# Ids and head parameters as rows, FFN weights transposed by DMA, loads in order of use, constant products on TensorE

## The chip, the cores and the metric

One Trainium2 chip, all 8 cores. Each core computes one of the 8 sequences with its own copy of the program and the same weights; the cores exchange nothing. The metric is the device time in microseconds (us) of the slowest core.

## What is computed

A sequence of 128 tokens and 512 channels per core (fp32). Cut to what matters:

```python
# 1 conditioning: base projection + LoRA of the 2 best of 8 experts per token
logits = x @ Wr.T + 5 * one_hot(lang_id)          # 8 experts
gates  = softmax(top2(logits)) spread over the 8 experts
h = x @ W.T + 2 * sum_e gates[e] * (x @ A[e].T) @ B[e].T
# 2 Mamba-2 mixer: 128 heads of 64, 8 B/C groups of 128 states
gate, hBC, dt = split(h @ in_proj_w.T)            # 8192, 8192 + 2048, 128
hBC = silu(causal_conv4(hBC) + conv_b)
dt  = softplus(dt + dt_bias);  a = -exp(A_log) * dt
y   = (C B^T * exp(segsum(a))) @ (hs * dt) + D * hs
y   = group_rms(y * silu(gate)) * norm_weight
x   = x + y @ out_proj_w.T
# 3 labelled LoRA, then an int8-quantised FFN (512 -> 1376 -> 512)
z = x @ W2.T + 0.5 * (x @ lora_A[label]) @ lora_B.T
q, s = quant_rows(rms(z) * rms_w);  Wq, ws = quant_rows(W)   # max |.| / 127, round
h = silu(q @ Wgq.T * s * wsg) * (q @ Wuq.T * s * wsu)
x = x + quant_rows(h) @ Wdq.T * ...
```

## The kernel before

The five engines run programs written out by hand, with semaphores. Channels lie on partitions, the 128 tokens along the free axis.

**Head.** `xT`, the router `crt`, the LoRA `cat`, the conditioning weights `cwt` (1 MB, in two halves by output columns), `cbt` and the dt weights `wdt` are loaded by SyncE. TensorE makes the logits (L938), the low rank product (L942), the base product of four output tiles (L952) and adds the gated LoRA (L956). VectorE makes the top-2 gates in some 21 small steps (L654 to L679), each waiting for the one before. The language id (`idi`), the label (`lab_i`) and the two head parameters (`hpar`) are loaded as columns: one 4-byte element on each of 128 partitions.

**dt and segments.** `dt` goes through ScalarE, GpSimd and VectorE; GpSimd splits the result into three bf16 `parts` [128 heads, 3, 128]. SyncE stores them to `seg_rows` in HBM (L331), waits, and loads them back as `rows` (L336), so that TensorE can spread the row of a head over 128 partitions by a product with a column of `pick` (`spread`, L992: eight heads, eight products of 128 columns, into the two banks `psS`).

**B/C stage.** The input projection is 36 loads of 1 MB (`wq`, 6 slots, `load_w(i)`; slot i % 6 is free when projection i - 6 is done). Projections 0 to 3 are the B/C channels (NBC = 4), 4 and 5 the first two hs quads, 6 gate quad 0, then hs and gate in turn (`hs_index`, `gate_index`). `project_conv` writes psH[c % 2] and waits for the taps of c - 2. For each quad c ScalarE makes `conv_in`, VectorE twelve tap steps (`taps`, L701), ScalarE silu (`conv_act`).

**Loop over 16 quads q (NQ).** TensorE: hs transposes of q (L1014), projection of hs quad q + 2 (L962), `spread(q + 1)`, scan product of q (L1023), square sum in even q (L1029), projection of gate q + 1, output product of q - 1 (L1051, `wo`, 4 slots), then `turn_raw`. VectorE: X, raw scales, mask products, taps, scans, y and xg. ScalarE: exp, silu, norm scaling, squares, and copies out of psS.

**FFN weights** are quantised in 15 units: 11 of gate/up (two 128x512 blocks, `w_gate_up`), 4 of down (128x1408, `w_down`). A unit is loaded by SyncE into `raw` (2 slots), VectorE makes its row scales (`raw_scales`, L766 to L770), GpSimd rounds it (`round_raw`) and keeps it as bf16 in `q_raw` (`keep_raw`, 2 slots), TensorE transposes it in blocks of 128 into the psS banks (`turn_raw`, L1002: eight transposes, for a down unit eleven), ScalarE copies it to `guT` or `wdT` (`keep_turned`). `spread` waits for these copies, as they share the banks. Unit 0 (`PRE_UNITS`) goes ahead of the loop.

**SyncE's queue** holds all loads in one order: after w5 it waits for `parts` (`dt_pool`), stores the segments, loads `acc` and wo(0), waits for the stores, loads the rows, w6, w7 and the LoRA weights, and then, for each q, raw unit q + 1, w(2q + 8), w(2q + 9), wo(q + 1). DMAs in this queue are issued in that order.

**Tail.** After the last output product: label LoRA, norm, FFN products, with `keep_clock` products on constants (L1125) in two places.

## Time and profile before

| | us |
|---|---|
| median of the runs | 289.2 |
| lowest run | 288.55 |
| the profiled execution, whole | 287.55 |
| its span, slowest core (core 3) | 285.8 |
| spans of the 8 cores | 279.7 to 285.8 |

| engine | busy us | share of the span |
|---|---|---|
| TensorE (PE) | 267.5 | 94% |
| weight loads (PEld) | 217.9 | 76% |
| VectorE (DVE) | 214.0 | 75% |
| ScalarE (ACT) | 147.9 | 52% |
| GpSimd (POOL) | 79.0 | 28% |

The span runs from the first to the last instruction of one core in one profiled execution; the whole execution is 1.75 us longer. Busy time says how much an engine worked, not whether it set the end; that is for the chain of waits and the timelines. 70.06 MB are moved, 69.33 MB of them read from HBM.

### The profile page before, as it was taken

The page shows a single profiled execution, that of the slowest core. Times are in us where ns is not written, and L with a number is a line of the kernel's source. Part 1 is how long each engine was busy: PE and PEld are TensorE (multiplying, and loading weights), DVE is VectorE, ACT ScalarE, POOL GpSimd, SP SyncE. Part 2 cuts the span into 40 slices and gives each one's busy share as a digit, 9 for nine tenths or more (in the row PEclk, how much of TensorE's full clock was granted, in tenths as well). Part 3 has the DMA queues.
Part 4 walks back from the last instruction along what each step waited for, and adds up shares of the span by engine and source line. Part 5 has one row for each costly group of instructions (what it writes and reads, how often), then busy time and mean ns, then how long its engine had stood idle before and what let it go on. Part 6 is the DMA issues. An engine that isn't in the chain of part 4 may idle for free.

```text
span 285.8 us, 5488 instructions; the slowest of 8 cores (279.7 to 285.8 us)
## 1 busy us (share of the span) xinstructions
PE 267.5 (94%) x2082; PEld 217.9 (76%) x2082; DVE 214.0 (75%) x538; ACT 147.9 (52%) x292; POOL 79.0 (28%) x122
## 2 busy tenths in 40 slices
PE   4798897995999999999999999999999999999995
PEld 4698896995797979797878878797979796745444
DVE  2437879566889959895988698699959898732584
ACT  1065448285287473737555665548383838451131
POOL 1023300364070550415050405331550322100140
PEclk9999998999999999999999999999999999999999
DMA  5899939999999999999999795988594220404201
GB/s 139 250 331 316 347 122 281 316 319 342 336 350 345 336 335 349 336 313 327 344 321 350 239 355 176 376 225 328 176 371 140 63 122 2 147 2 139 101 1 37
DMA packets 14705, 70.06 MB, mean 245 GB/s; under 512 B 3357, under 2 KB 4791, under 8 KB 7767
## 3 DMA queue, kind: packets, MB, share of 16 engines
q1 hardware_dynamic: 14679, 69.71, 72.8%
q8 instruction: 16, 0.26, 0.4%
q14 instruction: 10, 0.08, 0.1%
HBM read 69.33 MB, written 0.37 MB: 244 GB/s over the span
## 4 chain that ended last, share of the span: by engine, by line
PE 73%; DMA 14%; DVE 4%; SPq 4%; POOL 2%; issue 1%; ACT 1%; DVEq 0%; POOLq 0%
PE psG L962 18%; PE psO L1051 17%; PE psH L962 15%; DMA raw<-w_gate_up 7%; PE psY L1023 5%; DMA seg_rows<-parts 4%; DMA cwt<-cond_wt 3%; PE psS L992 3%; PE psH L1051 2%; PE psS L1002 2%; PE psT L1014 2%; PE psH L952 1%; SPq L288 1%; PE psH L1192 1%; PE psT L1029 1%
## 5 line engine op out<-in xcount | busy, mean ns | idle before, releaser
L962 PE MATMUL psH<-hT,wq 128*128 128x128 f32 x640 | 75.1, 276 | 2.4 <-DVE cv L701 2.0
L962 PEld LDWEIGHTS psH<-hT,wq 128*128 128x128 f32 x640 | 73.0, 192 | 3.0 <-DVE cv L701 2.4
L701 DVE SCALAR_TENSOR_TENSOR cv<-psH,cw,cv 128x127 f32<-128x127 f32 (+2 forms) x240 | 63.0, 336 | 4.3 <-ACT cv L495 4.3
L962 PE MATMUL psG<-hT,wq 128*128 128x128 f32 x512 | 62.9, 282 | 2.1 <-DMA wq<-in_w 2.1
L962 PEld LDWEIGHTS psG<-hT,wq 128*128 128x128 f32 x512 | 60.0, 196 | 3.7 <-DMA wq<-in_w 2.2
L495 ACT ACTIVATE cv<-psH,cb,cw 128x128 f32<-128x128 f32 x80 | 30.1, 456 | 45.8 <-PE psH L962 45.6
L1051 PE MATMUL psO<-wo,xn 128*128 128x512 f32 x112 | 50.6, 593 | 0.0
L386 POOL TENSOR_TENSOR sq<-sq 128x256 f32<-128x256 f32 x15 | 11.7, 781 | 116.5 <-ACT sq L532 116.5
L716 DVE TENSOR_TENSOR_SCAN LM<-psS,keep_gt 128x512 f32<-128x512 f32 x32 | 37.2, 1202 | 0.0
L1051 PEld LDWEIGHTS psO<-wo,xn 128*128 128x128 f32 x112 | 20.1, 190 | 19.8 <-issue 15.7
L526 ACT ACTIVATE xn<-xg,ncol 128x128 f32<-128x128 f32 x64 | 20.4, 388 | 26.3 <-DVE xg L740 26.3
L728 DVE TENSOR_TENSOR X<-psT,dts 128x512 f32<-128x512 f32 x16 | 11.0, 689 | 23.7 <-PE psT L1014 23.7
L519 ACT ACTIVATE LM<-LM 128x512 f32<-128x512 f32 x32 | 19.2, 626 | 14.8 <-DVE LM L716 14.7
L434 POOL TENSOR_SCALAR raw<-raw,finv 128x512 f32<-128x512 f32 (+1 forms) x26 | 22.6, 880 | 11.5 <-DVE finv L770 11.5
L766 DVE TENSOR_REDUCE fmax<-raw 128x2 f32<-128x1024 f32 (+1 forms) x15 | 19.8, 1320 | 7.8 <-DMA raw<-w_gate_up 7.8
L724 DVE TENSOR_TENSOR LM<-LM,G 128x512 f32<-128x512 f32 x32 | 24.0, 792 | 0.8 <-ACT LM L519 0.8
L1023 PE MATMUL psY<-LM,X 128*64 128x128 f32 x256 | 17.5, 279 | 3.0 <-DVE X L728 3.0
L734 DVE SCALAR_TENSOR_TENSOR y<-hs,dcol,psY 128x128 f32<-128x128 f32 x64 | 17.5, 333 | 1.3 <-PE psY L1023 1.3
L1023 PEld LDWEIGHTS psY<-LM,X 128*64 128x64 f32 x256 | 13.6, 136 | 5.4 <-DVE X L728 3.9
L443 POOL TENSOR_SCALAR q_raw<-raw 128x1024 bf16<-128x1024 f32 (+1 forms) x15 | 16.9, 1130 | 1.3
L507 ACT ACTIVATE hs<-cv 128x512 f32<-128x512 f32 x20 | 12.7, 634 | 6.1 <-DVE cv L701 6.0
L1002 PEld LDWEIGHTS psS<-ident_b,q_raw 128*128 128x128 bf16 x132 | 8.6, 98 | 6.9 <-issue 6.8
(212 smaller groups left out, 276.7 us busy)
## 6 DMA issues: line engine op xcount, KB each, us to landing
wq<-in_w SPq DMA_DIRECT2D x36, 1024.0 KB, 14.1
wo<-out_w SPq DMA_DIRECT2D x16, 1024.0 KB, 11.2
raw<-w_gate_up SPq DMA_DIRECT2D x11, 512.0 KB, 13.6
raw<-w_down SPq DMA_DIRECT2D x4, 704.0 KB, 6.7
gu_s<-ws_dram SPq DMA_DIRECT2D x1, 1408.0 KB, 6.1
cwt<-cond_wt SPq DMA_DIRECT2D x2, 512.0 KB, 7.7
c2wt<-cond_wt SPq DMA_DIRECT2D x1, 1024.0 KB, 4.7
lat<-lora_at SPq DMA_DIRECT2D x1, 320.0 KB, 10.6
```

Source lines behind the costliest of these rows:

```text
L434: last = nc.gpsimd.tensor_scalar(part, part, finv[:, u % 2, i:i + 1], ROUND, ALU.mult, ALU.add)
L495: last = A(cv[c % 2][:, i, :], psH[c % 2][:, i * P:(i + 1) * P], ACT.Identity, bias=cb[:, n:n + 1], scale=cw[:, n, PAD:PAD + 1])
L519: A(part, part, ACT.Exp).then_inc(exp_done, 1)
L526: A(xn[q % 2][:, i, :], xg[q % 2][:, i, :], ACT.Copy, scale=ncol[:, QT * q + i:QT * q + i + 1]).then_inc(xn_done, 1)
L701: V.scalar_tensor_tensor(cv[c % 2][:, i, back_:SEQ], psH[c % 2][:, i * P:i * P + SEQ - back_], cw[:, QT * c + i, k:k + 1], cv[c % 2][:, i, ...
L716: V.tensor_tensor_scan(LM[q % 2][:, half * QH // 2:(half + 1) * QH // 2, :].rearrange("p h t -> p (h t)"), psS[half][:], keep_gt[:].rearra ...
L724: V.tensor_tensor(LM[q % 2][:, heads, :], LM[q % 2][:, heads, :], G[:, heads, :], ALU.mult).then_inc(m_done, 1)
L734: V.scalar_tensor_tensor(y2[:, i, :], hs[(NBC + q) % 2][:, i, :], dcol[:, QT * q + i:QT * q + i + 1], psY[:, i * P:(i + 1) * P], ALU.mult, ...
L766: V.tensor_reduce(fmax[:, 0:n], data, AX.X, ALU.max, apply_absolute_value=True).then_inc(raw_stats, 1)
L962: last = M(ps[:, t * P:(t + 1) * P], wq[i % W_SLOTS][:, k, t * P:(t + 1) * P], hT[:, k, :], start=k == 0, stop=k == KT - 1)
L1023: last = M(psY[HP * (h % 2):HP * (h % 2 + 1), h // 2 * P:(h // 2 + 1) * P], X[q % 2][:, h, :], LM[q % 2][:, h, :], start=True, stop=True)
L1051: last = M(out_bank(q)[:], xn[q % 2][:, i, :], wo[q % WO_SLOTS][:, i, :], start=q % 2 == 0 and i == 0, stop=q % 2 == 1 and i == QT - 1)
```

## The change

- Language id and label become one element each; VectorE makes one-hot rows of them, and TensorE adds the id row to the logits and spreads the label row by products with ones. `dt_bias` and `A_log` are loaded as two rows (`hrow`) and turned into columns by a TensorE transpose; ScalarE copies them out. These small loads and `crt` are issued by ScalarE.
- The top-2 gates take fewer steps (`V.max`), and the LoRA scale of 2 moves into ScalarE's copy `lows`.
- `cwt` is loaded and used in halves of the contraction rows, ahead of `cat`; the low rank product comes behind the base product.
- TensorE runs 20 products on constants (`keep_awake`, 128x256 bf16) ahead of the logits and 18 behind them.
- The segment store and the three row loads are issued by GpSimd; the store is one DMA. `seg_rows` is laid out by head, `rows` holds eight heads of one q in a partition row, and `spread` is two products of 512 columns.
- FFN units are transposed by DMAs of SyncE from `q_raw` straight into `guT` and `wdT`; `turn_raw` on TensorE and `keep_turned` on ScalarE are gone. `raw` has 3 slots.
- SyncE's order: no waits for the segments; `dcol` and `ncol` behind w4, raw unit 0 behind w3, `acc` in iteration 1, the LoRA weights in iteration 3, `select_lora` on GpSimd in iteration 6. VectorE makes unit 0's scales behind the taps of c = 2, and waits for `acc` in iteration 3.

```diff
+WARM_START, WARM_LOAD = 20, 18
 WARM_NORM, WARM_ROUND = 12, 16
...
+RAW_SLOTS = 3
...
-
-
-def parts_before(u):
-
-    return min(u, N_GU) + 2 * max(u - N_GU, 0)
-
-
-def parts_of(u):
-    return parts_before(u + 1) - parts_before(u)
...
-        raw, in_raw = region_of(lambda: [sb(f"raw{i}", [P, FP], F32) for i in range(2)])
+        raw, in_raw = region_of(lambda: [sb(f"raw{i}", [P, FP], F32) for i in range(RAW_SLOTS)])
...
-        idi = sb("idi", [P, 1], I32)
+        idi = sb("idi", [1, 1], I32)
...
 
-        seg_rows = nc.dram_tensor("seg_rows", [PARTS, NH, SEQ], BF16).ap()
...
-        def turned_into(u, part):
-
-            if u < N_GU:
-                return guT[:, :, GU_UNIT * P * u:GU_UNIT * P * (u + 1)]
-            return wdT[:, TURN * part:min(TURN * (part + 1), FT), (u - N_GU) * P:(u - N_GU + 1) * P]
-
-        turn_bank = lambda part: psS[part][:].bitcast(BF16)
+        def turns_of(u):
+
+            return GU_UNIT if u < N_GU else 1
+
+        def turns_before(u):
+
+            return 16 * sum(turns_of(v) for v in range(u % 2, u, 2))
...
-                need(sy, raw_kept, u - 1)
-                to, at = raw[u % 2], raw_loaded[u % 2]
+                need(sy, raw_kept, u - RAW_SLOTS + 1)
+                to, at = raw[u % RAW_SLOTS], raw_loaded[u % RAW_SLOTS]
...
+            def turn_raw(u):
+
+                sy.wait_ge(raw_kept, u + 1)
+                if u < N_GU:
+                    for i in range(GU_UNIT):
+                        n = GU_UNIT * u + i
+                        sy.dma_start_transpose(guT[:, :, n * P:(n + 1) * P], q_raw[u % 2][:, i * DM:(i + 1) * DM]
+                                               ).then_inc(turned[u % 2], 16)
+                else:
+                    sy.dma_start_transpose(wdT[:, :, (u - N_GU) * P:(u - N_GU + 1) * P], q_raw[u % 2][:]
+                                           ).then_inc(turned[u % 2], 16)
+
             sy.dma_start(xT[:], x_t).then_inc(x_loaded, 16)
-            sy.dma_start(crt[:], cond_rt).then_inc(x_loaded, 16)
+            for half in range(2):
+                rows_ = slice(half * KT // 2, (half + 1) * KT // 2)
+                sy.dma_start(cwt[:, rows_, :], cond_wt[:, rows_, :]).then_inc(cwt_loaded[half], 16)
             sy.dma_start(cat_[:], cond_at).then_inc(cat_loaded, 16)
-            sy.dma_start(idi[:], spread_of(lang_id).to_broadcast([P, 1])).then_inc(lang_loaded, 16)
-            for half in range(2):
-                cols = slice(half * DM // 2, (half + 1) * DM // 2)
-                sy.dma_start(cwt[:, :, cols], cond_wt[:, :, cols]).then_inc(cwt_loaded[half], 16)
             sy.dma_start(cbt[:], cond_bt).then_inc(cbt_loaded, 16)
             sy.dma_start(wdt[:], in_wdt).then_inc(wdt_loaded, 16)
-            sy.dma_start(hpar[:, 0:1], column_of(dt_bias)).then_inc(head_loaded, 16)
-            sy.dma_start(hpar[:, 1:2], column_of(a_log)).then_inc(head_loaded, 16)
-            load_w(0)
-            sy.dma_start(cw[:], conv_w).then_inc(conv_loaded, 16)
-            sy.dma_start(cb[:], conv_b).then_inc(conv_loaded, 16)
-            load_w(1)
-            load_w(2)
-            sy.dma_start(dcol[:], d_col).then_inc(par_loaded, 16)
-            sy.dma_start(ncol[:], norm_col).then_inc(par_loaded, 16)
-            sy.dma_start(lab_i[:], spread_of(label_id).to_broadcast([P, 1])).then_inc(par_loaded, 16)
-            load_w(3)
-            for u in range(PRE_UNITS):
-                load_raw(u)
-            for i in range(4, W_SLOTS):
+            for i in range(W_SLOTS):
                 load_w(i)
-
-            sy.wait_ge(dt_pool, DT_STEPS)
-            for r in range(PARTS):
-                sy.dma_start(seg_rows[r], parts[:, r, :]).then_inc(seg_stored, 16)
-            sy.dma_start(acc[:], x_tok).then_inc(acc_loaded, 16)
-            load_wo(0)
-            sy.wait_ge(seg_stored, 16 * PARTS)
-            for r in range(PARTS):
-                sy.dma_start(rows[PICK * r:PICK * (r + 1)], seg_rows[r].rearrange("(g j) t -> j g t", j=PICK)
-                             ).then_inc(rows_loaded, 16)
+                if i == 0:
+                    sy.dma_start(cw[:], conv_w).then_inc(conv_loaded, 16)
+                    sy.dma_start(cb[:], conv_b).then_inc(conv_loaded, 16)
+                if i == 3:
+                    load_raw(0)
+                if i == 4:
+                    sy.dma_start(dcol[:], d_col).then_inc(par_loaded, 16)
+                    sy.dma_start(ncol[:], norm_col).then_inc(par_loaded, 16)
             load_w(6)
             load_w(7)
-            sy.dma_start(lat[:], lora_at).then_inc(lora_loaded, 16)
-            sy.dma_start(lbt[:], lora_bt).then_inc(lora_loaded, 16)
+            load_raw(1)
+            load_w(8)
+            load_wo(0)
             for q in range(NQ):
-                if unit_of(q) is not None:
-                    load_raw(unit_of(q))
-                for i in (2 * q + 8, 2 * q + 9):
-                    if i < NBC + 2 * NQ:
-                        load_w(i)
+                if q < N_UNITS - 2:
+                    load_raw(q + 2)
+                if q >= 2:
+                    turn_raw(q - 2)
+                if 2 * q + 9 < NBC + 2 * NQ:
+                    load_w(2 * q + 9)
+                if 2 * q + 10 < NBC + 2 * NQ:
+                    load_w(2 * q + 10)
...
+                if q == 1:
+                    sy.dma_start(acc[:], x_tok).then_inc(acc_loaded, 16)
+                if q == 3:
+                    sy.dma_start(lat[:], lora_at).then_inc(lora_loaded, 16)
+                    sy.dma_start(lbt[:], lora_bt).then_inc(lora_loaded, 16)
+            turn_raw(N_UNITS - 1)
...
+            GP.dma_start(seg_rows, parts[:]).then_inc(seg_stored, 16)
+            pool.wait_ge(seg_stored, 16)
+            for r in range(PARTS):
+                GP.dma_start(rows[PICK * r:PICK * (r + 1)], seg_rows[:, r, :].rearrange("(j g) t -> j g t", g=QH)
+                             ).then_inc(rows_loaded, 16)
...
-                need(pool, turned, parts_before(u - 1) if u >= 2 else 0)
+                need(pool, turned[u % 2], turns_before(u))
...
-            select_lora()
             for q in range(NQ):
+                if q == 6:
+                    select_lora()
...
-                for part in range(parts_of(u)):
-                    act.wait_ge(turned, parts_before(u) + part + 1)
-                    to = turned_into(u, part)
-                    n, width = to.shape[1:]
-                    A(to, turn_bank(part)[:, 0:n * width].rearrange("p (k c) -> p k c", c=width), ACT.Copy).then_inc(turned_kept, 1)
-
-
+            row_of = lambda a: a.rearrange("(a n) -> a n", a=1)
+            act.dma_start(crt[:], cond_rt).then_inc(crt_loaded, 16)
+            act.dma_start(idi[:], row_of(lang_id)).then_inc(lang_loaded, 16)
+            act.dma_start(lab_i[:], row_of(label_id)).then_inc(label_loaded, 16)
+            act.dma_start(hrow[0:1, :], row_of(dt_bias)).then_inc(head_loaded, 16)
+            act.dma_start(hrow[1:2, :], row_of(a_log)).then_inc(head_loaded, 16)
+            act.wait_ge(route, 5)
+            A(st["e"][:], st["diff"][:], ACT.Exp).then_inc(route_exp, 1)
+            act.wait_ge(label_done, 1)
+            A(hpar[:, 0:2], psT[:, P:P + 2], ACT.Copy).then_inc(hpar_kept, 1)
+            A(hpar[:, 2:3], psT[:, P + 1:P + 2], ACT.Exp).then_inc(dt_act, 1)
             act.wait_ge(low_done, 1)
-            A(lows[:], psS[1][:, 0:SEQ], ACT.Copy).then_inc(low_copied, 1)
-            act.wait_ge(route, 15)
...
-            for u in range(PRE_UNITS):
-                keep_turned(u)
...
             V = nc.vector
...
+            logit = psS[0][:, 0:NE]
+
+            def after(n):
+
+                dve.wait_ge(route, n)
 
             dve.wait_ge(lang_loaded, 16)
-            step(V.tensor_copy(st["id"][:], idi[:]))
-            step(V.tensor_scalar(rt["lang"][:], ramp[:], st["id"][:], None, ALU.is_equal))
+            V.tensor_copy(id_f[:], idi[:]).then_inc(route, 1)
+            after(1)
+            V.tensor_scalar(lang_row[:], ramp[0:1, :], id_f[:], 5.0, ALU.is_equal, ALU.mult).then_inc(route, 1)
+            dve.wait_ge(label_loaded, 16)
+            V.tensor_copy(lab_f[:], lab_i[:]).then_inc(route, 1)
+            after(3)
+            V.tensor_scalar(lab_row[:], ramp[0:1, 0:NL], lab_f[:], None, ALU.is_equal).then_inc(label_ready, 1)
             dve.wait_ge(logits_done, 1)
+            V.max(rt["best"][:], logit).then_inc(route, 1)
+            after(4)
+            max1, max2 = rt["best"][:, 0:1], rt["best"][:, 1:2]
+            V.tensor_tensor(st["diff"][:], max2, max1, ALU.subtract).then_inc(route, 1)
+            V.scalar_tensor_tensor(rt["key1"][:], logit, max1, down[:], ALU.is_equal, ALU.mult).then_inc(route, 1)
...
+            dve.wait_ge(dt_act, 1)
+            V.tensor_copy(label_sel[:], psT[:, P + 2:P + 2 + NL]).then_inc(dve_consts, 1)
             V.tensor_copy(gexp[:], rt["gate"][:].unsqueeze(2).to_broadcast([P, NE, RC])).then_inc(gexp_done, 1)
...
             softplus_part()
             for c in range(NBC):
                 taps(c)
                 if c == 0:
-
                     dve.wait_ge(par_loaded, PAR_LOADS)
-                    V.tensor_copy(lab_f[:], lab_i[:]).then_inc(dve_consts, 1)
-                    dve.wait_ge(dve_consts, 4)
-                    V.tensor_scalar(label_sel[:], ramp[:, 0:NL], lab_f[:], None, ALU.is_equal).then_inc(dve_consts, 1)
                 if c == 1:
                     dve.wait_ge(dtT_done, 1)
                     V.tensor_copy(dts[:], psO[:, P:2 * P]).then_inc(dts_done, 1)
+                if c == 2:
                     for u in range(PRE_UNITS):
                         raw_scales(u)
...
-            dve.wait_ge(acc_loaded, 16)
...
+                if q == 3:
+                    dve.wait_ge(acc_loaded, 16)
...
+            def keep_awake(products):
+
+                for _ in range(products):
+                    M(psO[:, 0:2 * P], warm[:, 0:P], warm[:], start=True, stop=True)
+
+            pe.wait_ge(warm_ready, 1)
+            keep_awake(WARM_START)
+            pe.wait_ge(x_loaded, 16)
+            pe.wait_ge(crt_loaded, 16)
             for k in range(KT):
-                last = M(psS[0][:, 0:NE], xT[:, k, :], crt[:, k, :], start=k == 0, stop=k == KT - 1)
-            last.then_inc(logits_done, 1)
+                M(psS[0][:, 0:NE], xT[:, k, :], crt[:, k, :], start=k == 0, stop=False)
+            pe.wait_ge(route, 2)
+            M(psS[0][:, 0:NE], keep_src[0:1, :], lang_row[:], start=False, stop=True).then_inc(logits_done, 1)
+            keep_awake(WARM_LOAD)
+            for half in range(2):
+                pe.wait_ge(cwt_loaded[half], 16)
+                for o in range(KT):
+                    for k in range(half * KT // 2, (half + 1) * KT // 2):
+                        M(psC[o][:, 0:SEQ], cwt[:, k, o * P:(o + 1) * P], xT[:, k, :], start=k == 0, stop=False)
+                if half == 0:
+                    pe.wait_ge(consts, 7)
+                    pe.wait_ge(head_loaded, HEAD_LOADS)
+                    turn(psT[:, P:P + 2], hrow[:], ident[0:2, 0:2])
+                    pe.wait_ge(label_ready, 1)
+                    M(psT[:, P + 2:P + 2 + NL], keep_src[0:1, :], lab_row[:], start=True, stop=True).then_inc(label_done, 1)
             pe.wait_ge(cat_loaded, 16)
             for k in range(KT):
                 last = M(psS[1][:, 0:SEQ], cat_[:, k, :], xT[:, k, :], start=k == 0, stop=k == KT - 1)
             last.then_inc(low_done, 1)
-            for o in range(KT):
-                if o == KT - 1:
-
-                    pe.wait_ge(consts, 7)
-                    pe.wait_ge(gexp_done, 1)
-                    turn(psT[:, 0:SEQ], gexp[:].rearrange("p e r -> p (e r)"), ident[:]).then_inc(gt_done, 1)
-                pe.wait_ge(cwt_loaded[o * 2 // KT], 16)
-                for k in range(KT):
-                    M(psC[o][:, 0:SEQ], cwt[:, k, o * P:(o + 1) * P], xT[:, k, :], start=k == 0, stop=False)
+            pe.wait_ge(gexp_done, 1)
+            pe.wait_ge(dt_act, 1)
+            turn(psT[:, 0:SEQ], gexp[:].rearrange("p e r -> p (e r)"), ident[:]).then_inc(gt_done, 1)
...
-            def spread(q, kept):
+            def spread(q):
 
                 need(pe, scan_done, 2 * q)
-                need(pe, turned_kept, kept)
                 for half in range(2):
-                    for n in range(QH // 2):
-                        h = QH * q + half * QH // 2 + n
-                        last = M(psS[half][:, n * P:(n + 1) * P], pick[:, h % PICK:h % PICK + 1].to_broadcast([PARTS * PICK, P]),
-                                 rows[:, h // PICK, :], start=True, stop=True)
-                    last.then_inc(seg_ready, 1)
-
-            def turn_raw(u):
-                pe.wait_ge(raw_kept, u + 1)
-                for part in range(parts_of(u)):
-                    for k in range(TURN if u < N_GU else min(TURN, FT - TURN * part)):
-
-                        at = k % GU_UNIT * DM + k // GU_UNIT * P if u < N_GU else (TURN * part + k) * P
-                        last = turn(turn_bank(part)[:, k * P:(k + 1) * P], q_raw[u % 2][:, at:at + P], ident_b[:])
-                    last.then_inc(turned, 1)
...
-            pe.wait_ge(turned_kept, parts_before(N_UNITS))
+            pe.wait_ge(raw_stats, 3 * N_UNITS)
+            pe.wait_ge(scan_done, 2 * NQ)
...
+            for i in range(2):
+                pe.wait_ge(turned[i], turns_before(N_UNITS + (N_UNITS + i) % 2))
```

## Rows read from the trace of the kernel before

**Rows 1.** Page, busy time: us, share of the span, instructions.

```profile
PE 267.5 (94%) x2082; PEld 217.9 (76%) x2082; DVE 214.0 (75%) x538; ACT 147.9 (52%) x292; POOL 79.0 (28%) x122
```

**Rows 2.** Chain of waits in order of time, main loop: start, us, what.

```profile
78.50 0.45 PE psS L1002 x8
...
83.04 0.60 PE psS L992 x8
...
83.64 1.02 PE psY L1023 x16
...
88.66 3.44 PE psO L1051 x8
...
105.33 0.45 PE psS L1002 x8
...
198.92 0.61 PE psS L1002 x11
...
270.88 0.88 PE psG L1172 x4
```

**Rows 3.** Windows: stretch, length, busy (x count) of five engines, granted clock, DMA share, GB/s.

```profile
48.00:51.00 3.00, 3.00 (x16) 3.00 (x16) 3.00 (x12) 2.00 (x3) 0.00 (x0) 0.50 0.97 279
...
80.00:100.00 20.00, 19.93 (x178) 17.09 (x177) 18.68 (x47) 12.66 (x24) 8.35 (x11) 1.00 1.00 344
100.00:120.00 20.00, 20.00 (x152) 15.60 (x152) 15.35 (x36) 13.19 (x25) 5.50 (x9) 1.00 0.99 343
```

**Rows 4.** Timeline of TensorE: start, us, what; in brackets idle time before it.

```profile
17.42 3.74 PE L962 MATMUL psH<-hT,wq 128*128 128x128 f32 x32
...
47.26 5.47 PE L962 MATMUL psG<-hT,wq 128*128 128x128 f32 x32 [2.08 <-DMA wq<-in_w]
...
70.21 1.09 PE L1023 MATMUL psY<-LM,X 128*64 128x128 f32 x16 [2.98 <-DVE X L728]
...
78.79 0.61 PE L1014 MATMUL psT<-ident,hs 128*128 128x128 f32 x4
```

**Rows 5.** Timeline of SyncE's DMA issues: start, us taken to issue, what.

```profile
10.40 1.21 SPq L288 DMA_DIRECT2D wq<-in_w  x1
...
12.60 0.50 SPq L321 DMA_DIRECT2D ncol<-norm_col  x1
...
14.83 0.67 SPq L288 DMA_DIRECT2D wq<-in_w  x1
...
38.51 1.27 SPq L336 DMA_DIRECT2D rows<-seg_rows  x3
```

**Rows 6.** Timeline of VectorE: the first taps, and a wait.

```profile
23.11 3.16 DVE L701 SCALAR_TENSOR_TENSOR cv<-psH,cw,cv 128x127 f32<-128x127 f32 x12 [2.19 <-ACT cv L495]
...
66.74 1.22 DVE L766 TENSOR_REDUCE fmax<-raw 128x2 f32<-128x1024 f32 x1 [4.92 <-DMA raw<-w_gate_up]
```

**Rows 7.** Chain of waits, head: products of the conditioning weights.

```profile
10.04 3.79 PE psH L952 x16
...
13.83 0.94 PE psG L952 x8
```

**Rows 8.** DMA view, 6 to 8 and 40 to 42 us: packets; share of 16 engines.

```profile
DMA packets 326, 0.33 MB, mean 163 GB/s; under 512 B 7, under 2 KB 326, under 8 KB 326
...
q1 hardware_dynamic: 326, 0.33, 96.4%
...
DMA packets 345, 0.10 MB, mean 52 GB/s; under 512 B 342, under 2 KB 342, under 8 KB 342
...
q1 hardware_dynamic: 345, 0.10, 21.7%
```

**Rows 9.** DMA issues at 12.60, 10.40 and 14.83 us: KB, us from issue to landing.

```profile
ncol<-norm_col SPq DMA_DIRECT2D x1, 32.0 KB, 12.0
...
wq<-in_w SPq DMA_DIRECT2D x1, 1024.0 KB, 14.7
...
wq<-in_w SPq DMA_DIRECT2D x1, 1024.0 KB, 19.4
```

111 lines of the change are left out of this document (52 added, 59 removed).

## Prediction

> **What bounds the kernel now.** I read the page's busy table first [rows 1]: TensorE is busy 267.5 of 285.8 us. So what leaves TensorE shortens the end, as long as nothing else takes its place. The chain of waits in order of time [rows 2] shows this for the main loop: from 78.5 us on it hardly leaves TensorE. To be seen in one iteration are eight transposes of FFN weights (L1002, 0.45 us), the segment spread (L992, 0.55), the scan product (1.02) and the output product (3.44); beside them stand the transposes of hs and two projections of 1 MB. Two iterations take 105.33 - 78.50 = 26.8 us, 13.4 each. VectorE was busy 18.68 and 15.35 us of two stretches of 20 [rows 3], 0.85, or 11.4 us of each iteration.
>
> Ahead of the loop TensorE waits. Its timeline [rows 4] has short gaps behind VectorE's taps, one of 2.08 us behind a weight load, and one of 2.98 us behind X. The projection after the gap of 2.08 took 5.47 us instead of 3.74 [rows 4], and the granted clock in 48 to 51 us is 0.50, that is 1.2 GHz [rows 3]: just before, the engine had been idle. The SyncE timeline [rows 5] says why the load was late: SyncE waits for `parts`, stores the segments, waits for the stores, and issues the row loads at 38.51 and w6 behind them. The 2.98 us are the same debt: VectorE stands 4.92 us for a raw load [rows 6], and X comes behind it.
>
> In the head one fp32 product takes 3.79/16 = 0.237 us up to 13.8 us and 0.94/8 = 0.118 after it [rows 7], so the engine ran at half pace there. The first conditioning weights are used at 10.04 us.
>
> **The loop.** The change takes 15 turns off TensorE, one per unit of FFN weights. Behind 78.8 us remain eight of 0.45 (units 3 to 10) and four of 0.61 (eleven transposes each): 6.0 us [rows 2]. ScalarE loses the copies behind them; it is not on the chain, so I count nothing. The spread becomes two bf16 products of 512 columns instead of eight of 128; four of 512 columns advance the chain by 0.88 [rows 2], so two cost 0.44 instead of 0.55: 0.11 x 13 = 1.4 us. Loop: 7.5 us, and an iteration of about 12.8. VectorE's 11.4 fit under it.
>
> **The transposes as DMAs.** 22 transposes of 128x512 and four of 128x1408 go on SyncE's queue between the weight loads. The trace has none, so I bound T, the time that one of 128x512 (128 KB, 512 pieces of 256 bytes) takes of all 16 DMA engines. From below: in 40 to 42 us 345 packets, nearly all of 256 bytes, took 21.7% of 16 engines, 20 ns each [rows 8]: T = 512 x 20/16 = 0.64 us. From above: in 6 to 8 us 326 packets of 1 KB took 96.4%, 95 ns each: T = 3.0. I take 0.64, the row with the same piece size. What covers it: an iteration loads 3.67 MB, at 343 GB/s [rows 3] 10.7 us of 12.8. Two transposes fit while T is under 1.05; a down unit puts 2.75 T against 1.5 us of room. Over 11 and 4 units the overrun is 33 T - 29 us, and some 10 us of lead in the buffers at the loop's start cover its first part: loss = 33 T - 39, nothing up to T = 1.2. SyncE waits for `raw_kept` ahead of each; queued behind stand the next two projection weights and an output weight. They are issued two iterations ahead of use, so a delay of a third of an iteration costs nothing. GpSimd's next q_raw waits for the transposes of two units earlier; that makes it a few us late at most, with its reader two iterations away.
>
> The Trainium skill (VectorE: DVE Perf Modes, The three transpose paths) puts a 128x128 bf16 transpose at 1309 ns by DMA and at 390 ns on TensorE. Here eight on TensorE advance the chain by 0.45 us, 56 ns each [rows 2], so the page's TensorE figure is no throughput in this kernel. If its DMA figure were one, T would be an estimated 5.2 us and the transposes would set the pace.
>
> **The head.** SyncE's order becomes xT, both halves of cond_wt by contraction rows (4 KB runs instead of 1 KB), cat, cbt, wdt, w0. Ids and head parameters come as rows, on ScalarE's queue, and four loads of 128 four-byte pieces go. cond_wt's 1024 packets cost 1024 x 95/16 = 6.1 us [rows 8] against 3.1 at the loop's rate, 3.0 saved; the 512 small pieces cost between 0.6 (20 ns) and 3.0 (95 ns). I take 4 us in all for every later load; the ends are 6, and 0 if packets are not what limits there. 38 products on constants (128x256 bf16, 0.11 us each at full pace by the 0.88/4 for 512 columns, 0.22 at half) fill TensorE from 1.0 us. 20 at half pace end at 5.3; logits and id product 6.4; 18 more 8.3; 16 products of cond_wt's first half at 0.118 to 10.2; two row turns 0.4; second half 12.5; cat 13.4. The gates are ready by 11.5. Their turn, Hg and the cbt products to 15.0, wdt's products to 16.0, where the first projection starts instead of at 17.42 [rows 4]. Gain 1.4 us; 0 if full pace comes only behind the 38, 3 if weights and pace both come early.
>
> **The segment path.** The store and three row loads move from SyncE's to GpSimd's queue, behind `parts` at some 23.4. No weight waits for them any more. Queued behind them on GpSimd is the rounding of unit 0, which has no reader before the loop. The rows are needed at 43; before, the stores had landed by 38.5 in SyncE's crowded queue, and even that would do. So w6 goes out near 20 us, and the gap of 2.08, the 1.7 of clock behind it and the 2.98 behind the raw load go.
>
> **What is late next.** `dve.wait_ge(par_loaded)` still stands behind the taps of c = 0, but dcol and ncol are now loaded behind w4; they stood behind w2. Before, ncol landed at 12.60 + 12.0 = 24.6, and taps(0) ended at 26.3, so the wait was free [rows 5, 6, 9]. ncol came 0.5 us ahead of w2 (10.40 + 14.7 = 25.1). w4 landed at 14.83 + 19.4 = 34.2; less 4 it is 30.2, so ncol lands at 29.7, while taps(0) is done at 24.8: VectorE stands 4.9 us. Queued behind it are taps(1), for which TensorE's project(3) waits. Further: taps(1) 29.7 to 32.9, dts 0.3, taps(2) to 36.2, unit 0's scales 1.5 (moved here), taps(3) to 40.9. TensorE idles from 29.0 to 32.8, and I charge 1.7 us for the clock, as after the gap of 2.08. Projection 3 to 38.3, 4 to 42.5, 5 to 46.7, gate 0 to 51.4, hs(2) to 55.6, scan product 57.1, gate 1 60.9, then transposes, hs(3), spread, scan product and gate 2 to 70.2 and the first output product to 73.7. There before reads 78.79: 5.1 us gained, 6.8 if the clock does not fall. I take 5.5. With no stall on the parameters the same working ends at 68.0, a gain of 10.8. The supply meanwhile has w11, needed at 73, landed near 63, which is the lead of 10 us above.
>
> **Sum.** 5.5 + 7.5 = 13.0 us: the span goes from 285.8 to 272.8. The profiled execution took 287.55 in all, the median of the runs is 289.2, which is 1.65 above. 289.2 - 13.0 = 276.2 us. The tail stays: its loads wait for the same events, and the last transposes are issued with the last weights, far ahead of the FFN products that read them.
>
> **Rivals.**
> Parameters in time (0.20). Small loads overtake large ones more than 0.5 us, or all loads come earlier. For it: the bound of 6 us on the head's saving. Against: ncol's own lead was 0.5. Time 289.2 - 10.8 - 7.5 = 270.9.
> Transposes set the pace (0.17), the case of the other side. At T = 1.6 the loss is 33 x 1.6 - 39 = 14 us, the gain is gone and the time is 290; slower by over 2% from T = 1.75; at 3.0 the loss is 60 and the time 336. For it: the DMA share is 0.99 in 100 to 120 us already [rows 3], and a transpose writes in runs shorter than the packets priced here. Against: the 20 ns [rows 8]. The Trainium skill (DMA: Bandwidth & Descriptors, Latency and other measured facts) has 261 GB/s for a DMA transpose. By that T would be an estimated 0.5 us and stay hidden.
> VectorE sets the loop (0.13). If its idle 15% do not shrink with the iteration, the 7.5 us are not earned: 289.2 - 5.5 = 283.7. For it: 18.68 us busy of 20 in 80 to 100 [rows 3]. Against: 15.35 in the next 20.
> That the change does nothing is excluded by the 6.0 us of turns, which are on the chain.
>
> **Chances.** Forecast 0.50, rivals as given. About 2% (5.8 us) is what a measurement tells here. Faster 0.50 + 0.20 + 0.05 of the VectorE case = 0.75; same 0.08 of it and 0.05 of the transposes = 0.13; slower 0.12. Range: from 268 (parameters in time and 3 us in the head) to 288; above lies 0.13, below 0.05.
>
> **What would show it.** Right: no L1002 group; iterations of 12.8 us in the chain; VectorE idle for the parameters near 25 to 30 us and TensorE's first gap at 29; no wait for wq near 45; the hs transposes of q = 2 at 73. Wrong: TensorE waiting for wq or wo from mid-loop on (transposes too dear); VectorE without idle time in the loop; a first projection no earlier than 17.4.

## The result, and the profile after

The changed kernel takes 280.1 us in the median, against 288.55 for the kernel before beside it; the ratio is 0.971, with an interval of 0.967 to 0.974. So it is faster by 2.9 per cent, or 8.5 us, where the forecast had 13.0 us (289.2 to 276.2). The direction was right, and so was the gain of the main loop; most of the gain forecast ahead of the loop did not come. In the profiled executions the span goes from 285.8 to 278.7 us: 7.1 us. The profiled execution before was faster than all its timed ones (287.55 us in all against 287.83 to 289.2), which makes this difference smaller than the 8.5.

In many executions one die ran at a lower granted clock and took longer; times and ratios here leave them out, and "cores at" gives the median span over all cores whose clock was undisturbed. For the changed kernel it is 277.0 us. The experiments ran on several chips, so a number of cores is best compared with that of the kernel before on the same chip, which is given beside it.

The page of the changed kernel, its busy table and clock (as [rows 1]), and the landing of loads and transposes:

```profile
span 278.7 us, 5096 instructions; the slowest of 8 cores (275.2 to 278.7 us)
PE 263.7 (95%) x1897; PEld 208.3 (75%) x1897; DVE 212.3 (76%) x535; ACT 132.4 (48%) x274; POOL 84.6 (30%) x126
...
PEclk9999959999999999999999999999999999999999
DMA  6999999999999999999999999999999990303501
...
guT<-q_raw SPq DMA_TRANSPOSE x22, 10.1
```

TensorE is busy 3.8 us less, and the clock line has one dip, in the sixth slice (35 to 42 us), where before it was in the seventh (43 to 50). The chain of waits in order of time, of the changed kernel (as [rows 2] and [rows 7]):

```profile
10.49 21.87 DMA ncol<-norm_col
32.36 0.03 issue
32.39 3.17 DVE cv L719 x12
35.56 0.04 issue
35.60 6.68 PE psH L993 x32
...
69.00 0.53 PE psS L1020 x2
...
77.76 0.44 PE psT L1032 x4
78.20 3.57 PE psH L993 x32
81.77 0.53 PE psS L1020 x2
82.31 1.02 PE psY L1041 x16
83.33 0.31 PE psT L1047 x2
83.64 3.68 PE psG L993 x32
87.32 3.44 PE psO L1069 x8
90.76 0.46 PE psT L1032 x4
...
103.55 0.44 PE psT L1032 x4
```

Three things are to be seen. The chain starts in `ncol`'s load, issued at 10.49 and landed 21.87 us later, at 32.4. The projection behind it runs at half pace, 6.68 us where 3.74 is full pace. From 60 us on the chain is TensorE alone, and two iterations take 103.55 - 77.76 = 25.8 us, 12.9 each, where before they took 26.8 [rows 2]. TensorE's timeline, head of the changed kernel (as [rows 4]):

```profile
4.77 0.96 PE L962 MATMUL psS<-crt,xT 128*128 128x8 f32 x8
...
9.85 1.16 PE L970 MATMUL psH<-xT,cwt 128*128 128x128 f32 x8 [1.74 <-DMA cwt<-cond_wt]
...
17.75 7.31 PE L993 MATMUL psH<-hT,wq 128*128 128x128 f32 x64
...
35.60 6.66 PE L993 MATMUL psH<-hT,wq 128*128 128x128 f32 x32 [4.60 <-DVE cv L719]
...
77.60 0.60 PE L1032 MATMUL psT<-ident,hs 128*128 128x128 f32 x4
```

VectorE's timeline (as [rows 6]) and the windows around the stall (columns: us; busy and count of PE, PEld, DVE, ACT, POOL; clock; DMA share; GB/s):

```profile
23.50 3.16 DVE L719 SCALAR_TENSOR_TENSOR cv<-psH,cw,cv 128x127 f32<-128x127 f32 x12 [2.19 <-ACT cv L506]
32.39 3.16 DVE L719 SCALAR_TENSOR_TENSOR cv<-psH,cw,cv 128x127 f32<-128x127 f32 x12 [5.72 <-DMA ncol<-norm_col]
```

```profile
34.00:36.00 2.00, 0.40 (x2) 0.40 (x3) 2.00 (x10) 0.42 (x1) 0.75 (x2) 0.68 1.01 348
36.00:39.00 3.00, 3.00 (x16) 3.00 (x16) 3.00 (x13) 0.21 (x1) 0.00 (x0) 0.50 0.98 326
```

The taps of c = 1 wait 5.72 us for `ncol`, TensorE waits 4.60 for them, and the clock of 36 to 39 us is 0.50, 1.2 GHz. At q = 2 the kernel stands at 77.60 (hs transposes), 1.2 us ahead of the 78.79 of before. The other 5.9 us come in the loop.

These are the slowest cores. Over all eight the same transposes start at 72.7 to 78.8 us before and at 74.1 to 77.6 after, with medians of 76.2 and 76.3: ahead of the loop the change gives the typical core nothing. Core 6 shows what the wait costs. Its first projection starts last, at 20.25 us, so `ncol` makes it wait least, and its clock does not fall:

```profile
34.96 3.84 PE L993 MATMUL psH<-hT,wq 128*128 128x128 f32 x32 [1.46 <-DVE cv L719]
...
74.14 0.60 PE L1032 MATMUL psT<-ident,hs 128*128 128x128 f32 x4
```

It reaches q = 2 3.5 us ahead of core 5 and has the shortest span, 275.2 us.

The transposes show on SyncE and on GpSimd (timelines of 60 to 92 us, as [rows 5]):

```profile
63.69 6.65 SPq L309 DMA_TRANSPOSE guT<-q_raw  x2
...
76.89 5.40 SPq L309 DMA_TRANSPOSE guT<-q_raw  x2
```

```profile
75.37 1.12 POOL L453 TENSOR_SCALAR q_raw<-raw 128x1024 bf16<-128x1024 f32 x1 [5.79 <-DMA guT<-q_raw]
77.50 0.73 POOL L390 TENSOR_TENSOR sq<-sq 128x256 f32<-128x256 f32 x1 [1.01 <-ACT sq L543]
...
78.84 0.46 POOL L397 TENSOR_TENSOR sqsum<-sq,sq 128x128 f32<-128x128 f32 x1
...
89.12 1.04 POOL L453 TENSOR_SCALAR q_raw<-raw 128x1024 bf16<-128x1024 f32 x1 [7.48 <-DMA guT<-q_raw]
```

GpSimd stands 5.8 and 7.5 us in `keep_raw` for the transposes, and `squares(q)` is queued behind it. `sqsum` is done at 79.3; TensorE wants it at 83.3. That is 4 us of cover, and no more: this is where the experiments lead.

### The profile page after: what moved, and what is told of

It is laid out like the page before. It is cut to its first block, busy times and chain, and to the rows that moved or that the text cites. A ratio compares the mean times of both kernels' runs of the same rounds, so it can differ in the third digit from the quotient of the medians.

```text
span 278.7 us, 5096 instructions; the slowest of 8 cores (275.2 to 278.7 us)
## 1 busy us (share of the span) xinstructions
PE 263.7 (95%) x1897; PEld 208.3 (75%) x1897; DVE 212.3 (76%) x535; ACT 132.4 (48%) x274; POOL 84.6 (30%) x126
## 3 DMA queue, kind: packets, MB, share of 16 engines
q1 hardware_dynamic: 30055, 73.82, 88.3%
## 4 chain that ended last, share of the span: by engine, by line
PE 80%; DMA 8%; DVE 5%; SPq 3%; ACT 1%; issue 1%; POOL 0%; DVEq 0%
PE psH L993 22%; PE psG L993 21%; PE psO L1069 17%; DMA ncol<-norm_col 8%; PE psY L1041 6%; PE psS L1020 3%; PE psT L1032 3%; PE psH L1069 3%; DVE cv L719 2%; SPq L287 1%; PE psH L1205 1%; PE psT L1047 1%; PE psS L1157 1%; PE psY L1157 1%; DVE us L906 1%
## 5 line engine op out<-in xcount | busy, mean ns | idle before, releaser
L993 PE MATMUL psH<-hT,wq 128*128 128x128 f32 x640 | 77.7, 282 | 6.5 <-DVE cv L719 6.5
L993 PEld LDWEIGHTS psH<-hT,wq 128*128 128x128 f32 x640 | 75.8, 198 | 7.1 <-DVE cv L719 7.1
L993 PE MATMUL psG<-hT,wq 128*128 128x128 f32 x512 | 61.3, 278 | 0.0
L993 PEld LDWEIGHTS psG<-hT,wq 128*128 128x128 f32 x512 | 58.4, 192 | 2.2 <-issue 2.2
L453 POOL TENSOR_SCALAR q_raw<-raw 128x1024 bf16<-128x1024 f32 (+1 forms) x15 | 17.5, 1165 | 81.3 <-DMA guT<-q_raw 75.1
L742 DVE TENSOR_TENSOR LM<-LM,G 128x512 f32<-128x512 f32 x32 | 23.3, 772 | 1.0 <-ACT LM L530 0.9
L1041 PEld LDWEIGHTS psY<-LM,X 128*64 128x64 f32 x256 | 13.6, 136 | 6.8 <-issue 5.9
L1032 PEld LDWEIGHTS psT<-ident,hs 128*128 128x128 f32 x64 | 7.8, 141 | 7.4 <-issue 7.4
```

What stands on the lines that cost most here:

```text
L453: nc.gpsimd.tensor_scalar(q_raw[u % 2][:, 0:n], raw[u % RAW_SLOTS][:, 0:n], 1.0, -ROUND, ALU.mult, ALU.add).then_inc(raw_kept, 1)
L742: V.tensor_tensor(LM[q % 2][:, heads, :], LM[q % 2][:, heads, :], G[:, heads, :], ALU.mult).then_inc(m_done, 1)
L993: last = M(ps[:, t * P:(t + 1) * P], wq[i % W_SLOTS][:, k, t * P:(t + 1) * P], hT[:, k, :], start=k == 0, stop=k == KT - 1)
L1041: last = M(psY[HP * (h % 2):HP * (h % 2 + 1), h // 2 * P:(h // 2 + 1) * P], X[q % 2][:, h, :], LM[q % 2][:, h, :], start=True, stop=True)
```

## The experiments

**Earlier parameters, and no transposes.** The first four kernels ran on one chip. Two edits, and both at once:

```diff
 # a_early
+                    sy.dma_start(dcol[:], d_col)...        (behind conv_b)
+                    sy.dma_start(ncol[:], norm_col)...
-                if i == 4:  (the same two loads)
 # a_noturn
-            def turn_raw(u): ...                           (all 26 dma_start_transpose)
-                need(pool, turned[u % 2], turns_before(u))
```

`a_noturn` leaves out the transposes and GpSimd's wait for them; its FFN products run on ones, so its result is not the model's.

`a_early`: 

> The changed kernel with one edit: dcol and ncol are loaded behind cb (behind w0) instead of behind w4. Theory A (the wait for the parameters is what was lost ahead of the loop): VectorE starts the second taps at about 26.7 us instead of 32.39, TensorE's gap of 4.60 us and the half clock behind it (6.66 us for a projection of 3.74) go, the hs transposes of q = 2 start at 70.5 to 72 instead of 77.60, the span is 271.5 to 273 and the ratio to the kernel before about 0.947. Theory B (the DMA queue, whose share is above 1.0 from 60 to 220 us, is the real pace): TensorE starts the loop earlier but then waits for wq or wo, span 276 to 279, ratio 0.96 to 0.97.

`a_noturn`: 

> The changed kernel without the 26 transposing DMAs; guT and wdT hold ones, written by GpSimd behind unit 0, so the FFN products run on ones. Theory A (the transposes lie beside TensorE's work): same time as the changed kernel within 0.5 us, span 278 to 279, ratio 0.97; GpSimd's 75 us of waits for guT vanish without a gain. Theory B (they slow the loads and the rounding chain that the loop runs on): span at least 2 us shorter, ratio 0.963 or less. From the page's queue share the transposes should take some 37 us of all 16 engines, 1.1 us for each 128x512.

`a_early_noturn`: 

> Both edits: parameters behind cb, and no transposing DMAs (FFN products on ones). Theory A: same as with the parameters early alone, ratio about 0.947. Theory B (with an earlier loop the transposes bind): at least 2 us faster than the parameters early alone.

Measured, cores at (before, on this chip: 283.9; the changed kernel's 277.0 is not from this run): `a_early` 275.6, `a_noturn` 276.6, both 270.9. Without the transposes alone the time hardly moves (Theory A). With the early parameters alone the hs transposes of q = 2 come at 69.58, 8.0 us earlier than 77.60, and yet only some 1.5 us are left at the end: the head is as Theory A has it and the time as Theory B has it, but no projection waits for its weights, save one for 0.7 us in one core. With both, 6 us are left. So the transposes eat what the head gives, though they cost nothing while the head is late. TensorE's timeline of `a_early` shows the place:

```profile
69.58 0.60 PE L1031 MATMUL psT<-ident,hs 128*128 128x128 f32 x4
...
78.25 0.59 PE L1046 MATMUL psT<-ones,sqsum 128*128 128x1 f32 x2 [2.94 <-POOL sqsum L396]
78.70 6.54 PE L992 MATMUL psG<-hT,wq 128*128 128x128 f32 x32
...
88.52 0.60 PE L1031 MATMUL psT<-ident,hs 128*128 128x128 f32 x4
```

and GpSimd's and SyncE's timelines of the same kernel say who is late:

```profile
75.41 1.04 POOL L452 TENSOR_SCALAR q_raw<-raw 128x1024 bf16<-128x1024 f32 x1 [13.85 <-DMA guT<-q_raw]
76.42 0.72 POOL L389 TENSOR_TENSOR sq<-sq 128x256 f32<-128x256 f32 x1
```

```profile
55.67 15.37 SPq L309 DMA_TRANSPOSE guT<-q_raw  x2
```

The iteration takes 18.9 us instead of 13.0: 2.9 of wait and 3.0 behind it, nearly all of it the gate projection at 6.54 where 3.82 is full pace. The first pair of transposes is issued at 55.7, behind two weight loads, an output weight, `acc` and a raw load that were issued one upon the other, and lands at 75.4. GpSimd stands there for 13.9 us, the squares stand behind it, and `sum_squares` on TensorE waits. The six cores that reach q = 2 at 69 to 70 us all lose there, their iteration taking 14.7 to 19.0 us; the two that reach it at 73 lose next to nothing (13.1 and 13.5).

**Doubled transposes.** In `a_double` each transpose of the early units is issued twice (40 and 6 in place of 22 and 4).

> The changed kernel with 18 more transposes of 128x512 and 2 more of 128x1408 (each copy goes first into the place of the unit after next and is overwritten later): 23.5 more in units of 128x512. At 1.1 us of all engines each they add 26 us to a queue that is never empty from 2 to 225 us. Theory A (the loads have a large lead): up to 5 us slower than the changed kernel. Theory B (the queue is nearly full, so the lead is soon gone): 13 us or more slower, with waits of TensorE for wq, span 290 or more. The forecast's formula with T = 1.1 and twice the transposes says 33 x 2.2 - 39 = 34 us less what is not doubled (9.5 x 1.1), 23 us.

Measured: cores at 292.6, 15.6 more than the changed kernel; GpSimd now waits 100 to 112 us for the gate/up transposes. The size is Theory B's, but TensorE waits for `sqsum` (6.6 to 12.6 us in all, by core) and not for wq. So it does not tell the DMA engines from GpSimd's order; `a_double_sq` below does.

**GpSimd's order.** In the loop `squares(q)` and `group_root` go ahead of `keep_raw`:

```diff
             def squares(q):
+                need(pool, sq_steps, 2 * q)
                 ...
                 if unit_of(q) is not None:
                     round_raw(unit_of(q))
-                    keep_raw(unit_of(q))
                 ...
                 if q < NQ - 1:
                     squares(q)
                 if 2 <= q < EARLY and q % 2 == 0:
                     group_root(q // 2 - 1)
+                if unit_of(q) is not None:
+                    keep_raw(unit_of(q))
```

`a_early_sq` has this and the early parameters: 

> Edit on the changed kernel: d_col and norm_col are loaded right behind conv_b (as before), and in GpSimd's loop squares(q) and group_root stand ahead of keep_raw, which waits for the transposes. Theory A (the 8.0 us that the earlier parameters gave up to q = 2's transposes of hs was handed back at one place: the wait of 2.9 us of sum_squares for sqsum, because squares(1) stood behind keep_raw, and 3.0 us of half clock after it): no wait at L1046 or its like, hs transposes of q = 3 at 82.5 us where they were at 88.5, and the span 5 to 6 us under that of the kernel with the early parameters alone, about 270 to 272. Theory B (the transposes themselves, not what stands behind them on GpSimd, hold the loop once the head is faster): the wait comes back at another place, a projection that waits for its weights or a unit's load behind raw_kept on SyncE, and the span stays at 275 to 277.

Measured: ratio to before 0.954 (0.947 to 0.960), cores at 271.6 (before: 285.6). The same places of its timelines:

```profile
71.21 0.45 POOL L397 TENSOR_TENSOR sqsum<-sq,sq 128x128 f32<-128x128 f32 x1
76.88 1.04 POOL L453 TENSOR_SCALAR q_raw<-raw 128x1024 bf16<-128x1024 f32 x1 [5.22 <-DMA guT<-q_raw]
```

```profile
75.55 0.38 PE L1048 MATMUL psT<-ones,sqsum 128*128 128x1 f32 x2
75.79 3.82 PE L994 MATMUL psG<-hT,wq 128*128 128x128 f32 x32
```

The transposes land no earlier, at 76.9, but nothing that TensorE needs stands behind them. Theory A holds, and this version beats both kernels. The forecast's rival "parameters in time" had 270.9 us for the whole execution; this version, with GpSimd's order mended as well, takes 275.9.

The other cells of the two-by-two (parameters early or not, squares first or not), on one chip (before there: 284.9):

`c_after`: 

> The changed kernel itself, as the level for the three beside it. Both theories: ratio to the kernel before 0.967 to 0.974, span about 278.

`a_early2`: 

> The changed kernel with d_col and norm_col loaded behind conv_b. Theory A (8.0 us come in ahead of the loop, 5.9 of them go back at sum_squares(0), where GpSimd's squares stand behind keep_raw): ratio to the kernel before 0.960 to 0.966, some 0.006 under the changed kernel's. Theory B (the loss in the one profile was an accident of that execution, and cores that start early mostly keep what they gained): ratio 0.945 to 0.955.

`a_sq`: 

> The changed kernel with squares(q) and group_root ahead of keep_raw on GpSimd, norm_col where the change has it. Theory A (GpSimd's order costs something only once the head comes early enough that the transposes' first landing is late against the squares): the same as the changed kernel within 0.4 per cent, span about 277 to 278. Theory B (GpSimd's order costs the changed kernel as well, in small waits at sum_squares): ratio 1 per cent under the changed kernel's.

Cores: the changed kernel 278.6, early parameters alone 278.5, the order alone 277.6. The ratios are 0.974 (0.967 to 0.982) for `a_early2` and 0.968 (0.962 to 0.973) for `a_sq`. In `a_early2` Theory A's mechanism is confirmed and its size was low: early parameters alone gave nothing at all here. In one core TensorE waits for `sqsum` at five places, 7.9 us in all. The 1 us of `a_sq` is too small to choose between its theories. Each edit alone is worth 0 to 1.5 us. The pair ran on another chip: by the ratios of whole times, 0.971 to 0.954, it is worth 4.9 us; by the cores, each against before on its own chip (6.3 and 14.0 us under it), 7.7.

**The segment path back on SyncE.** Store and row loads are issued behind w5 again, with their waits.

`a_segsp`: 

> The changed kernel with the segment store and its row loads issued by SyncE behind w5, with their waits for the decay steps and for the store, instead of by GpSimd. Theory A (that move was needed: SyncE stands at the store's landing to about 33 us, and w6, w7, raw1, w8 and wo0, issued from 25 us on in the changed kernel, come 7 us later): the first projections of the loop wait for weights, total 1 to 2 per cent longer. Theory B (the supply's lead of some 10 us takes 7 us in, as it did in the kernel before): the same within 0.4 per cent.

Measured: ratio 0.994 (0.989 to 0.998), cores at 284.4. Undoing the move costs 6 us, nearly the whole gain. But neither theory has the way: the hs transposes of q = 2 come at 77.18, as in the changed kernel. The loss is behind that, in the timelines of TensorE and GpSimd (core 5), at the place seen before:

```profile
86.82 0.58 PE L1048 MATMUL psT<-ones,sqsum 128*128 128x1 f32 x2 [3.90 <-POOL sqsum L403]
87.26 5.83 PE L994 MATMUL psG<-hT,wq 128*128 128x128 f32 x32
```

```profile
83.97 1.04 POOL L454 TENSOR_SCALAR q_raw<-raw 128x1024 bf16<-128x1024 f32 x1 [14.80 <-DMA guT<-q_raw]
```

The loads held up by the store come bunched at 37 to 56 us, and the first transposes (issue 15.7 us long from 63.3) land behind them. If that is all, the new order on GpSimd must give it back:

`a_segsp_sq`: 

> The changed kernel with the segment path on SyncE again, now with squares(q) and group_root ahead of keep_raw on GpSimd. Theory A (what the segment path on SyncE cost was not supply: its first transposes landed late behind the bunched loads, GpSimd's squares stood behind them, and TensorE lost the wait and the half clock at sum_squares(0)): no wait at sum_squares, the cores back from 284.4 to 277 to 278.5, ratio to the kernel before 0.968 to 0.978. Theory B (the loads issued late are themselves late for the projections once sum_squares no longer waits): projections wait for wq in 80 to 130 us, cores at 281 or above.

Measured: 0.971 (0.965 to 0.977), cores at 277.7 (before: 284.9). All of the 6 us is back; TensorE waits in no core for `sqsum`, and in one, 1.6 us, for wq. So the move of the segment path pays here because it keeps the queue clear for the first transposes, not because a weight came in time.

**The price of a transpose.** `a_double_sq`: 

> Every transpose of the early units issued twice, with the parameters behind conv_b and squares(q) ahead of keep_raw on GpSimd. Theory A (doubling costs mostly through the order on GpSimd, which stands in keep_raw for the doubled landings): the cores at 276 to 281, where the doubled kernel without that order stood at 292.6. Theory B (the added transposes take the DMA engines from the weights, 1.1 us of all 16 each: 18 more of 128x512 and 2 more of 128x1408 are some 26 us of them, against a lead of about 10): projections wait for wq, cores at 286 to 293.

Measured: 1.025 (1.017 to 1.033), cores at 289.4 (before: 284.9), from 282.3 to 293.3 in the profiled execution. Theory B. With the order mended no core waits for `sqsum`, and every core waits for weights, 4.2 to 13.2 us in all (TensorE's timeline of core 2, the fastest):

```profile
138.80 3.81 PE L1000 MATMUL psH<-hT,wq 128*128 128x128 f32 x32 [0.80 <-DMA wq<-in_w]
...
153.14 3.81 PE L1000 MATMUL psH<-hT,wq 128*128 128x128 f32 x32 [1.33 <-DMA wq<-in_w]
...
167.17 3.81 PE L1000 MATMUL psH<-hT,wq 128*128 128x128 f32 x32 [0.81 <-DMA wq<-in_w]
```

Iterations there take (167.17 - 138.80)/2 = 14.2 us with four transposes each. Less the 10.7 us of the loads, that is an estimated 0.9 us of all 16 engines per transpose. The page's queue rows give 1.1: the loads' queue took 88.3 per cent of 278.7 us in the changed kernel, 246.1 us, against 75.8 per cent of 277.5, 210.3 us, on the same core of `a_noturn`; the 35.8 us are for what counts as 33 transposes of 128x512 (22, and four of 2.75 times the area). Against the kernel before it is 38.0 us, or 1.15.

**The transposes alone.** `b_turns` is the kernel before with DMA transposes in place of TensorE's, and nothing else.

> Edit on the kernel before: only the FFN weights' transposes go from TensorE to DMA transposes on SyncE (issued behind the next unit's load), with ScalarE's copies out of PSUM left out; loads, head, segment path and spread stay. Theory A (the loop's gain of the changed kernel, 6.1 us, comes from the 12 or 13 groups of eight transposes that left TensorE's order, and nothing else in the loop gave anything): iterations 12.9 us where they were 13.4, the span 6 us under 285.8, so about 280, ratio 0.978. Theory B (the DMA transposes need the loads' new order and the third raw slot; in the old order each transpose of 10 us stands between SyncE's weight loads): TensorE waits for projections' weights or VectorE for raw, ratio 0.99 to 1.02.

Measured: 0.989 (0.982 to 0.997), cores at 282.6 (before: 285.6). Both theories hold a part. Later iterations take 12.8 to 13.0 us, but half of the 6 us goes back early in the loop. In five of the six cores at full clock the iteration of q = 2 takes 15.7 to 17.1 us, where before it took 13.6; in the sixth the one ahead of it takes 19.0. In those five TensorE waits 2.9 to 3.9 us for `r_col`, a step of the group norm on VectorE; in core 0, where it is 3.24 us at 92.6, VectorE had just stood 2.25 us for a raw load, with `r_col` queued behind. The kernel lacks the new order of the loads and the third raw slot; that one of them gives the other 3 us is likely, but was not tried.

**The head's parts.** `a_cols` has cond_wt by output columns again, `a_nowarm` has no constant products.

`a_cols`: 

> Edit on the changed kernel: cond_wt in halves by output columns and its products in that order, as before, instead of halves by input rows. Theory A (the halves by input rows had nothing to do with the late cwt: in the stretch of 4 to 6 us the DMA engines moved only 94 GB/s whatever the load's shape, as the first loads start up): first projection within 0.3 us of 17.75, total the same as the changed kernel's within 0.5 per cent, since norm_col sets what follows. Theory B (the larger pieces of the row halves, 4 KB where the columns gave 2 KB, are the slow ones): cwt's first half at 8.5 us or earlier, first projection at 16.5, total still the same.

`a_nowarm`: 

> Edit on the changed kernel: the 38 constant products of the head are left out. Theory A (they hold the clock for the head's products, whose order is bound by loads and route until 17.75 us, and norm_col decides what follows): the logits take 1.9 us again and the 64 products on cwt about twice as long, first projection 2 to 3 us later, hs transposes of q = 2 under 1 us later as the wait for norm_col takes most of it in, total within 0.5 per cent. Theory B (with a cold clock the route and the segment path are late too, and the scan of q = 0 with them): total 2 to 4 us longer, ratio 0.98 to 0.985.

Measured (before: 285.6): `a_cols` 0.979 (0.975 to 0.984), cores at 279.4; first projection over the eight cores from 16.6 to 20.3, as in the changed kernel (16.3 to 20.3). So the layout does not decide when cond_wt can be used. It does change the rate, where Theory A had it the same: in 4 to 6 us the engines move 159 to 197 GB/s by core, against 76 to 111 in the changed kernel, and in 8 to 10 us 235 to 277 against 391 to 424, so it comes out even. Whether `a_cols` is slower at all is not settled: its cores stand at 0.978 of before, as do those of `c_after`, and six of them wait 0.5 to 3.6 us for `sqsum`. `a_nowarm` 0.971 (0.965 to 0.976), cores at 277.8: the first projection starts at 18.0 to 21.8, some 3 us later, and yet the hs transposes of q = 2 start at 73.6 to 76.4, no later than in the changed kernel (74.1 to 77.6); six cores then wait 1.0 to 4.4 us for `sqsum`. `ncol`'s landing takes the 3 us in. In this kernel the 38 products give nothing; what they would give with the parameters early was not tried.

`a_early_sq_cat` moves the products on cond_at between the halves of cond_wt: 

> The early parameters and squares ahead of keep_raw, and in the head the eight products on cond_at moved between the two halves of those on cond_wt, so that ScalarE's copy and Hg are ready before the last of them. Theory A (the 0.58 us that TensorE waits for Hg goes, nothing else): 0.6 us less than with the two alone, cores at 270 to 272, ratio 0.950 to 0.956. Theory B (cond_at lands after cwt's second half on the slow cores, and the products behind it wait): 0 to 1 us more.

Measured: 0.949 (0.941 to 0.957), cores at 271.5 (before: 284.9). A miss for Theory A: the wait for Hg, the gated LoRA rows from VectorE, is still 0.45 us, and against before the cores stand at 0.953, the version without this edit at 0.951. Nothing gained.

## Why the prediction was right and wrong, point by point

- **The loop's turns: right.** 6.0 us forecast. The last output products start at 251.20 before and 244.11 after, 7.1 us, of which 1.2 was there at q = 2: 5.9. Iterations are 12.9 (12.8 forecast).
- **The spread: wrong, 1.2 of 1.4 us.** "Two cost 0.44 instead of 0.55": they cost 0.53 to 0.54 in the chain, a gain of 0.2 us over the 13. The 0.88 for four was read from other products, of the FFN; why these two take 0.27 each and not 0.22 was not tested.
- **Every later load 4 us earlier: wrong.** This step failed first. w0 landed at 15.8 (before 17.2), w1 at 20.7 (21.5), w4 at 32.0 (34.2): 0.8 to 2.2 us. The saving of 4 was worked from packets: larger pieces of cond_wt, and small pieces left out. But in 4 to 6 us the engines moved only 94 GB/s in the new order (profiled core), and with the old pieces (`a_cols`) cond_wt could be used as early. So larger pieces saved nothing by themselves; what holds the loads down in the first 8 us stays open. The end at 0 of the bound, "if packets are not what limits there", allowed for it.
- **The first projection at 16.0: wrong.** 17.75 on the profiled core. Over the cores it is 16.3 to 20.3 (median 16.8), before 16.2 to 18.3 (17.2): I had read one core's 17.42 as the kernel's. The warm clock was real (logits in 0.96 us, not 1.88), and TensorE then waited 1.74 us for cond_wt.
- **What is late next: right in place, short in size.** The wait stands where it was put, at the taps of c = 1. `ncol` was forecast at 29.7, 0.5 us ahead of w4, and came at 32.4, 0.4 behind it; 1.8 of the 2.7 us are w4's. TensorE resumes at 35.6 instead of 32.8 (2.8 us). For the clock 1.7 was charged and 2.9 paid (6.66 - 3.74), 1.2 more. These two terms make 4.0 us: the working had 5.1, rounded up to 5.5, and 1.2 came. So 1.2 came of 5.5 ahead of q = 2 and 5.9 of 7.5 behind it, 7.1 of 13.0. That the 1.2 came at all is in part luck of the core: the median over the cores did not move.
- **The transposes: price wrong, effect right by a narrow margin.** T was 0.64 and is 0.9 to 1.15, just under the 1.2 from which the sum charged a loss; `a_noturn` confirms that they cost the changed kernel next to nothing. The pieces were as priced: 17,728 more packets than in `a_noturn` for 4.3 MB, some 250 bytes each. The Trainium skill (DMA: Bandwidth & Descriptors, Latency and other measured facts) with its 261 GB/s put T at an estimated 0.5 us, and the measured 0.9 to 1.15 decides. The 1309 ns of the Trainium skill (VectorE: DVE Perf Modes, The three transpose paths) for one 128x128 block would make an estimated T of 5.2 if it were a throughput; measured, it is not one.
- **GpSimd "a few us late at most, with its reader two iterations away": wrong in what it overlooked.** It named the reader of q_raw and not what is queued behind the wait on GpSimd, `squares`, whose reader is TensorE in the same iteration. The changed kernel had 4 us of cover and paid nothing in the profiled execution; in that of `c_after` three cores waited 2.4 to 2.8 us for `sqsum`. It also closed the rival "parameters in time": with them in time and this order, the cores stay at 275.6 to 278.5, and only with both edits do they reach 271.6.
- **The segment path: right that it must move, wrong why.** The gap behind wq, its clock and the wait for X did go, but the parameters' wait lay over them. Its worth, 6 us, is the first transposes' landing.
- **The rivals.** Transposes as the pace needs twice their number (`a_double_sq`). VectorE did not set the loop: TensorE is busy 20.00 of 20 us in 80 to 100 and in 100 to 120, though VectorE, with 19.86 and 18.18, is busier there than before.

## What to carry to other kernels

When a wait is added to an engine, list what is queued behind it and who reads that in the same iteration; here moving the short squares ahead of such a wait is worth 5 to 8 us. In the changed kernel it is so only together with an earlier load; with the segment path back on SyncE it was so by itself. Edits that each give about nothing alone can be worth this much together, so test the pair before dropping one. And read a start time on all cores, not on one, before a gain in it is put in a sum.
